# Cross-attention and mixture of experts: the fifth tile's rows padded and loaded ahead of the expert pads, all pads on SyncE

### What is the reference?

```python
def _L0_xattn_ref(x, weight):                    # x: (4, 512, 512), weight: ctx_2048 (4, 512, 512)
    xq = quant_dequant_act_1x128(x)              # fp8 e4m3 rounding in blocks of 1x128
    wq = quant_dequant_weight_128x128(weight)    # and of 128x128
    return jnp.einsum('emk,enk->emn', xq, wq)

def _L0_ffn_ref(x, Wr, Wg, Wu, Wd):              # E = 8 experts, K = 2, D = F = 512
    probs = jax.nn.softmax(x @ Wr, axis=-1)
    topk_w, topk_idx = jax.lax.top_k(probs, K)
    topk_w = topk_w / jnp.sum(topk_w, axis=-1, keepdims=True)
    output = jnp.zeros_like(x)
    for i in range(E):
        sel = topk_idx == i
        w_i = jnp.sum(topk_w * sel.astype(x.dtype), axis=-1, keepdims=True)
        h = jax.nn.silu(x @ Wg[i]) * (x @ Wu[i])
        output = output + w_i * (h @ Wd[i])
    return output

x = x + _L0_xattn_ref(_layernorm(x, axis=-1), ctx_2048)
x = x + _L0_ffn_ref(_layernorm(x, axis=-1), L0_ffn_Wr, L0_ffn_Wg, L0_ffn_Wu, L0_ffn_Wd)
```

### What does the change do?

SyncE writes the pad of the fifth tile's expert, stores result 0, and loads the fifth tile's rows, before it writes the eight pads. It writes all eight itself, after these rows have landed, then stores result 1 and waits for the pads; the loop on SyncE begins one tile later. GpSimd writes none, so that its loads of the second expert's gate and up weights stand next to each other, with only their buffers' waits between them. Nothing changes on TensorE, VectorE and ScalarE.

```diff
--- before.py
+++ after.py
@@ -40,7 +40,6 @@
 NCLEAR = NFULL - 6
 
 FIRST_TILES = TB * 2
-PADS_BY_SP = 5
 
 PAIR = 2
 
@@ -247,8 +246,7 @@
         w_split, w_first_two, w_ready = sem("w_split"), sem("w_first_two"), sem("w_ready")
         w_high = sem("w_high")
         early_cleared, early_shift = sem("early_cleared"), sem("early_shift")
-        counts_done, first_padded, second_padded = sem("counts_done"), sem("first_padded"), sem("second_padded")
-        padded_pool = sem("padded_pool")
+        counts_done, own_padded = sem("counts_done"), [sem(f"own_padded{i}") for i in range(3)]
         rows_known, dve_h = sem("rows_known"), sem("dve_h")
         diag_ready, rows_mixed, row_moved = sem("diag_ready"), sem("rows_mixed"), sem("row_moved")
         ident_turned = sem("ident_turned")
@@ -287,7 +285,8 @@
         def table_value(eng, column, low, high=NTILE):
             return eng.value_load(tab[0:1, column:column + 1], min_val=low, max_val=high)
 
-        def tile_numbers(eng):
+        def tile_numbers(eng, done=EARLY + 1):
+
 
             tiles_ = table_value(eng, T_TILES, NFULL)
 
@@ -296,8 +295,8 @@
                 return nc.s_assert_within((tiles_ & bits_below) + least, least, least + min(bits_below, NTILE - NFULL),
                                           skip_runtime_bounds_check_because="no more than NTILE - NFULL tiles lie beyond NFULL")
 
-            first = [begin(b, EARLY + 1) for b in range(BITS + 1)]
-            return tiles_, first, [begin(b, EARLY) for b in range(BITS + 1)]
+            first = [begin(b, done) for b in range(BITS + 1)]
+            return tiles_, first, [begin(b, done - 1) for b in range(BITS + 1)]
 
         def tiles_of(eng, tile, always, tiles_, first, before_):
 
@@ -308,9 +307,9 @@
                         tile(first[b] + i, before_[b] + i)
             always(first[BITS], before_[BITS])
 
-        def pad_expert(eng, e, done=padded):
+        def pad_expert(eng, e):
             pad = eng.value_load(tab[0:1, T_PAD + e:T_PAD + e + 1], min_val=0, max_val=ZROW - P)
-            eng.dma_start(grouped[ds(pad, P), :], zero[:, :]).then_inc(done, 16)
+            eng.dma_start(grouped[ds(pad, P), :], zero[:, :]).then_inc(padded, 16)
 
         block = ctx.enter_context(nc.Block())
 
@@ -367,10 +366,10 @@
 
 
             sp.wait_ge(table_ready, 1)
-            pad_tile(EARLY, first_padded)
+            pad_tile(EARLY, own_padded[0])
             for parity in scattered[2]:
                 sp.wait_ge(parity, 16 * (NT - EARLY_TILES))
-            sp.wait_ge(first_padded, 16)
+            sp.wait_ge(own_padded[0], 16)
 
             def load_rows(t):
                 row = sp.value_load(tab[0:1, ds(T_ROW + t, 1)], min_val=0, max_val=ZROW)
@@ -382,17 +381,23 @@
 
             sp.wait_ge(rows_ready, EARLY)
             load_rows(EARLY)
-            pad_tile(EARLY + 1, second_padded)
+            pad_tile(EARLY + 1, own_padded[1])
             sp.wait_ge(results_cleared, 16)
-            sp.wait_ge(second_padded, 16)
+            sp.wait_ge(own_padded[1], 16)
             sp.wait_ge(rows_ready, EARLY + 1)
             load_rows(EARLY + 1)
-            for e in range(PADS_BY_SP):
+            pad_tile(EARLY + 2, own_padded[2])
+            store_result(0)
+            sp.wait_ge(own_padded[2], 16)
+            sp.wait_ge(rows_ready, EARLY + 2)
+            load_rows(EARLY + 2)
+
+            sp.wait_ge(rows_loaded, 16 * (EARLY + 3))
+            for e in range(E):
                 pad_expert(sp, e)
-            store_result(0)
-            numbers = tile_numbers(sp)
-            sp.wait_ge(padded, 16 * (PADS_BY_SP + 1))
-            sp.wait_ge(padded_pool, 16 * (E - PADS_BY_SP))
+            store_result(1)
+            numbers = tile_numbers(sp, EARLY + 2)
+            sp.wait_ge(padded, 16 * (E + 1))
 
             def rows_and_result(t, p):
 
@@ -402,7 +407,7 @@
                 sp.dma_start(results[ds(p * P - P, P), :], yt[:, :]).then_inc(yt_stored, 16)
 
             def always(first, before_):
-                with sp.Fori(0, NFULL - EARLY - 1) as i:
+                with sp.Fori(0, NFULL - EARLY - 2) as i:
                     rows_and_result(first + i, before_ + i)
 
             tiles_of(sp, rows_and_result, always, *numbers)
@@ -482,9 +487,6 @@
             pool.wait_ge(rows_ready, EARLY + 1)
             wait_alone(pool, w_first_two, 1)
             load_weights(1, 0, 0)
-            pool.wait_ge(rows_loaded, 16 * (EARLY + 2))
-            for e in range(PADS_BY_SP, E):
-                pad_expert(pool, e, padded_pool)
             wait_alone(pool, w_ready, 1)
             load_weights(1, 1, 1)
             pool.wait_ge(mix_ready, 1)
```

### What does the profiler show before the change?

One profiled execution on the slowest core, in us unless ns is written; L12 is line 12 of the kernel. 1 busy time (PEld: TensorE's weight loads), 2 busy tenths in 40 slices (PEclk: granted clock), 3 DMA queues, 4 the chain that ended last, 5 costly groups with the idle time before them and its releaser, 6 DMA issues.

```text
span 508.1 us, 8473 instructions
## 1 busy us (share of the span) xinstructions
PE 458.7 (90%) x2153; PEld 348.8 (69%) x2154; DVE 237.0 (47%) x446; ACT 216.9 (43%) x446; POOL 232.4 (46%) x152
## 2 busy tenths in 40 slices
PE   2079997999989899999999999999999999999890
PEld 1055555556678678888888888888888888888640
DVE  6999999896977122243122122221221222212265
ACT  1597999883535133323223233232232332322310
POOL 1100000746761891971962860592682098524161
PEclk9999999997989989999999999999999999999997
DMA  8729500305565863443452452165165142754378
GB/s 296 284 70 376 176 0 2 152 18 208 191 240 162 315 226 124 143 156 124 157 163 106 145 193 78 60 204 169 42 217 156 42 145 74 218 178 137 117 262 298
DMA packets 32980, 81.60 MB, mean 161 GB/s; under 512 B 3840, under 2 KB 3840, under 8 KB 32960
## 3 DMA queue, kind: packets, MB, share of 16 engines
q0 software_dynamic: 11888, 42.88, 25.3%
q1 hardware_dynamic: 20496, 37.44, 22.0%
q10 hardware_dynamic: 576, 1.05, 0.5%
HBM read 51.81 MB, written 29.54 MB: 160 GB/s over the span
## 4 chain that ended last, share of the span: by engine, by line
PE 70%; DVE 15%; DMA 7%; issue 3%; ACT 1%; SPq 1%; POOLq 1%; POOL 1%; DVEq 0%; ACTq 0%
PE ps L1362 54%; PE ps L1295 7%; PE ps L1352 3%; PE ps L1395 3%; DMA grouped<-zero 2%; PE ps L1322 2%; DVE stats L882 2%; DVE xn L851 1%; DMA first_slot<-results,yrow_i 1%; DMA x<-in_x_dram 1%; DVE xn L853 1%; DMA rows<-grouped 1%; DVE cmaxp L829 1%; DVE x L901 1%; DVE slot_i L947 1%
## 5 line engine op out<-in xcount | busy, mean ns | idle before, releaser
L1362 PE MATMUL ps<-wsplit,rT 128*128 (+1 forms) x864 | 211.5, 400 | 0.4 <-DVE rT L967 0.4
L1362 PEld LDWEIGHTS ps<-wsplit,rT 128*128 128x128 f32 x864 | 160.4, 189 | 36.6 <-DVE rT L967 0.6
L1362 PE MATMUL ps<-wsplit,hT 128*128 (+1 forms) x432 | 111.1, 406 | 2.0 <-DVE hT L977 1.6
L448 POOL TENSOR_TENSOR wsplit<-wraw,wsplit 128x2048 fp32r<-128x2048 f32 x22 | 101.2, 4602 | 1.8
L1362 PEld LDWEIGHTS ps<-wsplit,hT 128*128 128x128 f32 x432 | 79.6, 191 | 18.9 <-issue 2.4
L973 DVE TENSOR_TENSOR hid<-ps,sg 128x512 f32<-128x512 f32 x36 | 24.9, 692 | 137.1 <-PE ps L1362 133.9
L446 POOL TENSOR_SCALAR wsplit<-wraw 128x2048 fp32r<-128x2048 f32 x22 | 42.2, 1920 | 100.1 <-PE ps L1362 92.1
L464 POOL DMA_INDIRECT grouped<-x,slot_i x32 | 34.7, 1086 | 86.1 <-DVE x L916 76.4
L977 DVE TENSOR_TENSOR hT<-ps,hT 128x512 fp32r<-128x512 f32 x36 | 24.9, 692 | 97.2 <-ACT hT L629 97.2
L1295 PE MATMUL ps<-cT,xT 128*128 128x512 f32 x128 | 63.5, 644 | 0.9 <-ACT xT L598 0.9
L620 ACT ACTIVATE rT<-ps 128x512 fp32r<-128x512 f32 x37 | 22.1, 598 | 90.5 <-PE ps L1352 90.5
(11 more groups left out here) (186 smaller groups left out, 457.1 us busy)
## 6 DMA issues: line engine op xcount, KB each, us to landing
rows<-grouped SPq DMA_DIRECT2D x37, 260.0 KB, 2.7
results<-yt SPq DMA_DIRECT2D x36, 256.0 KB, 2.7
wraw<-in_L_ffn_Wg_dram POOLq DMA_DIRECT2D x8, 1024.0 KB, 5.7
wraw<-in_L_ffn_Wu_dram POOLq DMA_DIRECT2D x8, 1024.0 KB, 5.9
wraw<-in_L_ffn_Wd_dram POOLq DMA_DIRECT2D x8, 1024.0 KB, 5.8
x<-in_x_dram SPq DMA_DIRECT2D x8, 512.0 KB, 9.1
results<-zero SPq DMA_DIRECT2D x1, 3840.0 KB, 15.6
out_dram<-x SPq DMA_DIRECT2D x12, 256.0 KB, 4.0
```

The lines of the kernel that those rows point to most:

```text
L448: nc.gpsimd.tensor_tensor(low, wraw[:, stage, :, :], high.bitcast(F32), ALU.subtract).then_inc((w_split, w_first_two, w_ready)[m], 1)
L1362: last = nc.tensor.matmul(bank[:, :], xT_[:, xp, k, :], w(wp, k), start=(k == 0 and xp + wp == 0), stop=(k == KC - 1 and xp == 1))
```

### What were the times without the change?

| | |
|---|---|
| time, median of 3 runs | 510.39 us (508.28 to 510.44) |
| profiled execution: its own time, and its span | 509.62 us, 508.1 us |
| TensorE matmul busy | 458.7 us (90%) |
| VectorE, ScalarE, GpSimd busy | 237.0, 216.9, 232.4 us |
| rows<-grouped, median from issue to landing | 2.7 us |
| chain that ended last: PE, DVE, DMA | 70%, 15%, 7% |
| chain that ended last: DMA grouped<-zero | 2% |

### What did the forecast say?

TensorE was taken to bound the kernel where the change acts, with one hole. 4.2 us removed less 1.8 us of new idle time gave 2.4 us gained of 510.39: 508.0 us, between 505.7 and 511.2.

### Did it help?

Slower: a run takes 1.9% more time than it did.

| | before | after |
|---|---|---|
| time, median | 509.81 us (508.28 to 510.44) | 517.80 us (517.04 to 523.57) |
| span of the profiled execution | 508.1 us | 515.4 us |

The ratio is 1.0186, with a 95% interval of 1.0108 to 1.0263: slower, by about 8 us in the medians of four executions each, and outside the range that was given.

A forecast was written before the change was run, and what follows sets the result against it.

The forecast's parts named there:

- the fifth tile's stop goes: TensorE before and behind the fifth tile's rows: 2.31 + 0.33 + 1.56 = 4.2 us on the path fall away.
- 1.8 us of new idle time: TensorE before the sixth tile: rows ready at 187.0, wanted at about 185.2, so 1.8 us of new idle time.
- the own pad: Pad of the fifth tile's expert on SyncE: issued near 160.6, landed near 164, with its rows landed by about 168.
- the landing of the last pad: Eighth pad on SyncE, issued near 178.4: 3 us to land in emptier DMA queues, between 2.06 and 6.07, so at 181.4.
- the pitch: SyncE's series of eight pads: 1.37 us from issue to issue, from near 168.8 to the eighth near 178.4.
- GpSimd's earlier load is free: GpSimd's second weight load comes some 7 us earlier, and nothing later waits for it.
- the clock after the new hole: Products behind the sixth tile's stop: no slow-clock cost counted in the sum, only 1.8 us of idle time.
- the old hole: TensorE's stop around the fifth tile before the change: 2.31 us idle, 0.33 more, 1.56 of slow matmuls, 4.2 us together.
- the strongest way to a slower kernel: Two weight loads crowd the fifth tile's pad and rows by 4 us; hole near 6 us, about 513 us; slower 0.08.

### Why was the prediction wrong?

**What made the kernel slower.** SyncE writes eight pads of zeros and may load the next tile's rows only when the last has landed. The change put a whole round ahead of this series (the fifth tile's own pad, its landing, the fifth rows, their landing), and two weight loads of 1 MB now travelled beside that round. The series therefore began 13.51 us later (173.47 against 159.96), while the tile that waits for it, now the sixth, is wanted only 9.3 us later. With all eight pads in one queue the last was issued another 1.81 us later, and its landing and that of the rows took 2.03 us more. TensorE stood 11.13 us before the sixth tile, where it had stood 2.31 us before the fifth. The new order, the two weight loads set back to back and the eight pads in one queue meet on this path; what each costs by itself is told further down. In the hole before the sixth tile the mean granted clock fell to 0.54 of full speed, where 1.00 stands for the level of 2.4 GHz and 0.5 for that of 1.2, as the table by stretches shows (columns: stretch, its length, each engine's busy time with its number of instructions, granted clock, DMA share, GB/s):

```profile
core 0: us, PE busy (x) PEld busy (x) DVE busy (x) ACT busy (x) POOL busy (x), PEclk, DMA share, GB/s
...
175.00:181.00 6.00, 5.60 (x27) 4.40 (x26) 0.76 (x2) 0.32 (x1) 5.38 (x3) 1.00 1.03 375
188.00:195.00 7.00, 0.00 (x0) 0.00 (x0) 0.69 (x1) 1.44 (x3) 0.69 (x1) 0.54 0.71 230
```

**The step that was right: the fifth tile's stop goes.** The forecast had a gain of 2.4 us: 4.2 us fall away before and behind the fifth tile's rows, and 1.8 us of new idle time come before the sixth's. The fifth rows are turned after the change with no idle time before them; 0.40 us of idle time is left ahead of the next products.

**The step that failed first: the own pad.** The forecast had the fifth tile's own pad landed in 3.4 us and the fifth rows landed 7.4 us after the pad's issue (160.6 to 168). The pad took 8.98 us and the rows landed 13.5 us after its issue (172.74). So the eight pads, which were to begin near 168.8, 8.8 us later than before and within the 9.3 us of one tile, began at 173.47. The DMA view of that stretch of the changed kernel (queues with packets, MB and share of time; then issues with KB and us to landing) shows what travelled with it:

```profile
q0 software_dynamic: 544, 2.10, 48.6%
q1 hardware_dynamic: 432, 0.79, 24.4%
...
wraw<-in_L_ffn_Wg_dram POOLq DMA_DIRECT2D x1, 1024.0 KB, 7.4
wraw<-in_L_ffn_Wu_dram POOLq DMA_DIRECT2D x1, 1024.0 KB, 10.8
rows<-grouped SPq DMA_DIRECT2D x1, 260.0 KB, 3.3
grouped<-zero SPq DMA_DIRECT2D x1, 260.0 KB, 9.0
results<-yt SPq DMA_DIRECT2D x1, 256.0 KB, 9.5
```

Two weight loads of 1 MB had gone out 2.2 and 1.4 us before the pad. The pad (9.0 us), the store (9.5) and the second weight load (10.8) landed within a microsecond of each other, from 168.3 to 169.2: a small transfer landed when nearly all that was in flight had drained. The packets of GpSimd's queue (q0) and of SyncE's (q1) from 161 to 164 us, and then from 164 to 167 us:

```profile
q0 software_dynamic: 232, 0.88, 89.2%
q1 hardware_dynamic: 8, 0.02, 1.8%
...
q0 software_dynamic: 200, 0.82, 67.6%
q1 hardware_dynamic: 194, 0.37, 32.5%
```

The pad and the store had been issued at 159.28 and 159.68, yet in the first three microseconds SyncE's queue hardly moved. In the next three both moved alike, with 2.2 times the bytes for the queue with the larger packets. The Trainium skill (DMA: Bandwidth & Descriptors, section on queues, rings and completion order) states that each DMA engine takes turns, packet by packet, between the queues that it has work for. The trace agrees from 164 to 167 us, with 200 packets against 194; from 161 to 164 us, with 232 against 8, it doesn't show such turns, and why SyncE's packets didn't move then is shown by no run here.

**The second: the landing of the last pad.** Taken as 3 us, it was 7.29. The forecast let the queues be emptier there although GpSimd, freed of its pads, loads and splits earlier. Its third load of 1 MB and the next one in its timeline (start, duration, issue, idle time before):

```profile
171.93 0.81 POOL L444 DMA_DIRECT2D wraw<-in_L_ffn_Wd_dram  x1 [0.60 <-POOL wsplit L453]
...
179.95 0.79 POOL L444 DMA_DIRECT2D wraw<-in_L_ffn_Wg_dram  x1 [0.59 <-POOL wsplit L453]
```

From 173 to 177 us GpSimd's queue moved 222 packets and SyncE's none, though four pads had been issued. From 173 to 183 us SyncE's queue moved 864 packets, which is six pads at 144 each (the three transfers above took 432); the last two, issued at 180.72 and 181.82, moved from 183 us on, beside the load issued at 179.95. With the second and the third load held back (the third until the pads had landed), the last pad landed in some 3.4 us.

**The third: the pitch.** 1.37 us from issue to issue was forecast, (181.82 - 173.47)/7 = 1.19 us measured. This error went the other way and was worth 1.3 us.

**The fourth: that GpSimd's earlier load is free.** It was judged by whether anything waits for GpSimd later. Its price lies in what travels beside it. With nothing but the two loads put back to back in the old kernel the time rose by 0.5% (0.3 to 0.7): the fourth tile's rows took 5.14 us to land instead of 3.22, and the stop before the fifth tile grew from 2.31 to 4.08 us. With the second load held back in the changed kernel, the stop before the sixth tile fell from 11.13 to 8.29 us and the time from 517.80 to 515.37 us. As ratios to the old kernel measured beside each, the two times are 1.86% (1.08 to 2.63) and 1.24% (0.96 to 1.52) longer, and these intervals overlap, so the gain rests on the traces.

**The fifth: the clock after the new hole.** The forecast priced the old hole at 4.2 us, of which 1.56 us were slow products behind it, but the new one of 1.8 us at its idle time alone, and gave no reason. Behind the new hole the turning and the 12 down products took 1.12 and 4.12 us, where those of the tile before took 0.60 and 3.06: 1.6 us that the sum didn't have. What a hole of 1.8 us would have cost isn't shown; behind one of 1.21 us, in the kernel with three pads given back to GpSimd, the 12 products took 3.06 us.

**The ledger of the parts.** Each part alone, in the old kernel: back to back loads +0.51% (0.30 to 0.72), all eight pads on SyncE +0.62% (0.34 to 0.90), the new order +0.22% (-0.14 to 0.59). They add up to 1.35% against 1.86% (1.08 to 2.63) for the three together. None of them alone reaches even the lower bound of the loss, so no single part is the cause. The first two are shown to cost by themselves, and in both the trace shows the same path longer, from the fourth rows over the last pad's landing to the next rows. The new order isn't shown to cost anything by itself. Whether the parts add or make each other worse isn't settled, as the intervals allow both.

**The loss that the forecast did name.** The forecast named crowding by the two weight loads as the strongest way to a slower kernel, with 513 us and a hole of 6 us. The mechanism was there, but it was counted once, at the own pad. It also struck at the last pads (4.3 us over the forecast) and at the sixth rows (0.8).

**Why no variant was shown faster than the old kernel.** In the new order, with the up and down weights loaded later, the time was 513.74 us: TensorE still stood 6.29 us for the sixth rows, and another 1.71 us for the split weights, which now came late. With three pads given back to GpSimd behind the fifth rows it stood only 1.21 us for the rows (fewer pads in SyncE's queue, but also no weight load beside the last of them), but 9.78 us for the weights, and the time was 519.03 us. With the own pad written before the fourth rows, the fourth rows took 8.29 us in its place (515.48 us). Three resources meet within 25 us: SyncE's queue, GpSimd's time and the DMA engines. In each variant a part of the wait was left, or came back at another of them.

### What carries over to other kernels?

When a wait for a series of transfers stands on the path, moving the series behind one more tile pays only if that tile's own round (write, landing, load, landing) is shorter than the tile's compute; here it delayed the series by 13.5 us, against 9.3 us of compute. Cost a small transfer by all the bytes in flight when it is issued, not by its own size, and ask of every load that is moved earlier which small transfers on the path it will now travel with. When a variant brings nothing, look in the trace for the wait that took the old one's place before judging the idea: 1.21 us for rows and 9.78 us for weights looked, in the time, like no effect at all.

### What the hardware did that was not expected

- A pad of 260 KB landed in 2.06 us alone, in 5.43 and 6.61 us beside one weight load of 1 MB and a store, and in 8.19 and 8.98 us beside two and a store.
- With transfers of SyncE outstanding, its queue moved 8 packets from 161 to 164 us while GpSimd's moved 232, and none from 173 to 177 us while GpSimd's moved 222. No run here explains it.
- A series of eight pads on SyncE was issued every 1.19 us after the change, nearly all of it reading the address and issuing; GpSimd's own issue of one took 0.54 us against 0.34 on SyncE.
- After the change the DMA engines were busy 0.97 of the time from 181 to 183 us, yet moved 145 GB/s, with the last pads and a weight load outstanding: 25 packets of GpSimd's queue took 70.2% of the engines' time. From 179 to 181 us the packets of the pads alone had moved at 390 GB/s. No run here explains it.
